# Dense attention: a third turn of probabilities and a value product between two pairs of score banks

## The edit

On all three engines quad 2 moves to between score banks 0 and 1 and banks 2 and 3. TensorE turns quad 2 and multiplies quad 0 there, then forms the other two banks, then the ahead task. ScalarE writes both remaining high halves before the first exponential. VectorE writes the low half of quad 2 between the maxima of banks 1 and 2, and the low half of quad 3, the row sum and the reciprocal before the ahead task's subtraction.

```diff
--- before.py
+++ after.py
@@ -583,11 +583,12 @@
                                                         start=(m, a, w) == (0, 0, 0), stop=(m, a) == (REP - 1, 1))
                     last.then_inc(s[DONE[kind]], 1)
 
-                def form_scores(g, u, i):
+                def form_scores(g, u, i, banks):
                     tile = TILES * g + i
                     if i == 0:
                         pe.wait_ge(s["qt_lo"], nth("QT", 1, g))
-                    for k, (lo, n) in enumerate(BANKS):
+                    for k in banks:
+                        lo, n = BANKS[k]
                         if i == 0:
                             pe.wait_ge(s["kt_lo"], nth("KT", k, g))
                         wait(pe, s["exp_done"], NB * (tile - 1) + k + 1)
@@ -627,14 +628,17 @@
                         turn_probs(tile, oi, 0)
                         turn_probs(tile, oi, 1)
                     if not last:
-                        form_scores(g, u, i)
+                        form_scores(g, u, i, (0, 1))
+                    if old:
+                        turn_probs(tile, oi, 2)
+                        apply_values(tile, oi, 0, og, opar)
+                    if not last:
+                        form_scores(g, u, i, (2, 3))
                     for x_ in ahead:
                         task(*x_, g, u)
                     if old:
-                        apply_values(tile, oi, 0, og, opar)
-                        turn_probs(tile, oi, 2)
+                        turn_probs(tile, oi, 3)
                         apply_values(tile, oi, 1, og, opar)
-                        turn_probs(tile, oi, 3)
                     for x_ in amid:
                         task(*x_, g, u)
                     if old:
@@ -780,11 +784,9 @@
                         task(*x_, g, u)
                     if old:
                         probs_high(tile - 1, oi, 2)
+                        probs_high(tile - 1, oi, 3)
                     if not last:
                         exponent(tile, i, 0)
-                    if old:
-                        probs_high(tile - 1, oi, 3)
-                    if not last:
                         exponent(tile, i, 1)
                     for x_ in amid:
                         task(*x_, g, u)
@@ -838,10 +840,13 @@
                                                                   ALU.mult, ALU.mult, accum_out=qss[:, n, q:q + 1])
                         last.then_inc(s["q_ss"], 1)
 
-                def row_max(tile, i):
-                    for k, (lo, n) in enumerate(BANKS):
+                def row_max(tile, i, banks):
+                    for k in banks:
+                        lo, n = BANKS[k]
                         dve.wait_ge(s["qk_done"], NB * tile + k + 1)
                         nc.vector.reduce_max(mx[:, i % 2, k:k + 1], scores[:, lo:lo + n], AX.X).then_inc(s["bank_max"], 1)
+
+                def row_top(tile, i):
                     dve.wait_ge(s["bank_max"], NB * tile + NB)
                     nc.vector.tensor_reduce(negmax[:, i % 4:i % 4 + 1], mx[:, i % 2, :], AX.X, ALU.max, negate=True).then_inc(s["negmax_ready"], 1)
 
@@ -865,13 +870,17 @@
                         probs_low(tile - 1, oi, 0)
                         probs_low(tile - 1, oi, 1)
                     if not last:
-                        row_max(tile, i)
+                        row_max(tile, i, (0, 1))
+                    if old:
+                        probs_low(tile - 1, oi, 2)
+                    if not last:
+                        row_max(tile, i, (2, 3))
+                        row_top(tile, i)
+                    if old:
+                        probs_low(tile - 1, oi, 3)
+                        row_sum(tile - 1, oi)
                     for x_ in ahead:
                         task(*x_, g, u)
-                    if old:
-                        row_sum(tile - 1, oi)
-                        probs_low(tile - 1, oi, 2)
-                        probs_low(tile - 1, oi, 3)
                     for kind, n in projected(i, prep):
                         raw_rows(kind, n, g + 1, 1 - u)
                     for x_ in amid + behind:
```

## The program it belongs to

```python
q = rms_norm(draft @ Wq.T); k = rms_norm(kv_in @ Wk.T); v = kv_in @ Wv.T
q, k = rope(q), rope(k)
scores = einsum('bhqd,bhkd->bhqk', q, k) * SCALE
probs = softmax(scores, axis=-1)
attn = einsum('bhqk,bhkd->bhqd', probs, v)
return attn @ Wo.T
```

## Where the time went without the edit

| what | value |
|---|---|
| time, median of 3 (lowest to highest) | 2024.64 us (2023.96 to 2026.19) |
| the profiled execution's own time | 2021.87 us |
| its span | 2019.7 us |
| mean granted TensorE clock | 0.921 |
| busy over the span: PE, DVE, ACT, POOL | 86%, 72%, 53%, 53% |
| from 250 to 1280 us (attention), PE busy | 987.57 us of 1030 us, clock 0.99 |
| there, idle of PE before L604 (turn), by issue | 16.6 us in 5 gaps |
| there, idle of PE before L555 (project), by L819 on DVE | 12.6 us in 13 gaps |
| L754, high half of a quad, ACT, mean of one | 572 ns, x512 |
| L857, low half of a quad, DVE, mean of one | 651 ns, x512 |
| L844, maximum of a score bank, DVE, mean of one | 632 ns, x512 |
| L760, exponential of a bank, ACT, mean of one | 653 ns, x512 |
| L735, copy of a KV task out of `aux`, ACT, idle before it, by PE | 83.3 us over x128 |
| sum of the four row sums (L850) and reciprocal (L852) in one slot | 0.15 and 0.17 us |

### Profiler output for the unedited kernel

The page is one execution under the profiler, slowest core; times in us unless marked ns, Lnnn a source line. Parts: engine busy times, 40 slices in busy tenths (PEclk is TensorE's granted clock), DMA queues, the critical chain, the costliest instruction groups (busy, mean ns, idle before and its releaser), DMA issues. The chain is left out here.

```text
span 2019.7 us, 44161 instructions
## 1 busy us (share of the span) xinstructions
PE 1746.2 (86%) x14532; PEld 1336.1 (66%) x14663; DVE 1457.1 (72%) x3945; ACT 1071.5 (53%) x2650; POOL 1079.1 (53%) x1636
## 2 busy tenths in 40 slices
PE   3347999999999999999999999994799999179997
PEld 3334788787787787777787778774455555037974
DVE  7736877876876876886876887862956676575646
ACT  3314666676676676675676676661223333064543
POOL 4512966775775775775775775710046665063110
PEclk9666999999999999999999999996899999685998
DMA  6691021021021022021021020144249887420100
GB/s 258 242 359 75 2 86 54 34 86 56 34 86 62 28 86 73 17 86 64 26 86 70 20 86 12 60 130 178 87 123 275 271 269 238 141 58 16 40 13 25
DMA packets 74760, 202.58 MB, mean 100 GB/s; under 512 B 9945, under 2 KB 40770, under 8 KB 71170
## 3 DMA queue, kind: packets, MB, share of 16 engines
q1 hardware_dynamic: 61346, 163.70, 23.8%
q0 software_dynamic: 9984, 30.42, 4.4%
q10 hardware_dynamic: 3168, 5.24, 0.7%
HBM read 161.67 MB, written 37.66 MB: 99 GB/s over the span
## 5 line engine op out<-in xcount | busy, mean ns | idle before, releaser
L857 DVE TENSOR_TENSOR att_pT<-att_pT 128x512 bf16<-128x512 f32 (+1 forms) x512 | 321.9, 651 | 197.3 <-ACT att_pT L754 194.6
L616 PE MATMUL att_out<-att_V,att_pT 128*128 128x128 bf16 x5760 | 385.9, 219 | 10.0 <-DVE att_pT L857 8.3
L754 ACT ACTIVATE att_pT<-att_pT 128x512 bf16<-128x512 f32 (+1 forms) x512 | 278.3, 572 | 199.6 <-PE att_pT L604 199.5
L616 PEld LDWEIGHTS att_out<-att_V,att_pT 128*128 128x128 bf16 x5760 | 350.2, 98 | 36.7 <-DVE att_pT L857 19.6
L760 ACT ACTIVATE att_prob<-att_scores,att_negmax 128x512 f32<-128x512 f32 (+1 forms) x512 | 329.6, 653 | 14.6 <-DVE att_negmax L846 13.4
L595 PE MATMUL att_scores<-att_K,att_Q 128*128 128x512 bf16 (+1 forms) x1408 | 300.3, 362 | 7.7 <-issue 1.3
L844 DVE TENSOR_REDUCE att_mx<-att_scores 128x1 f32<-128x512 f32 (+1 forms) x512 | 292.1, 632 | 2.9 <-PE att_scores L595 2.7
L604 PE MATMUL att_pT<-att_ident,att_prob 128*128 128x128 f32 x1920 | 277.9, 276 | 16.6 <-issue 16.6
L595 PEld LDWEIGHTS att_scores<-att_K,att_Q 128*128 128x128 bf16 x1536 | 152.5, 99 | 147.8 <-issue 9.1
L555 PE MATMUL att_aux<-att_wkv,att_kvT 128*128 128x256 bf16 x1440 | 187.9, 282 | 42.7 <-DMA att_kvT<-kv_s 21.1
L604 PEld LDWEIGHTS att_pT<-att_ident,att_prob 128*128 128x128 f32 x1920 | 211.2, 142 | 18.3 <-issue 17.5
(11 more groups left out here) (300 smaller groups left out, 3210.4 us busy)
## 6 DMA issues: line engine op xcount, KB each, us to landing
moe_wa<-in_wa_l SPq DMA_DIRECT2D x80, 480.0 KB
att_kvT<-kv_s SPq DMA_DIRECT2D x16, 1920.0 KB
att_tab<-tab_s SPq DMA_DIRECT2D x16, 960.0 KB, 12.1
att_wq<-wq_s SPq DMA_DIRECT2D x16, 512.0 KB
att_wo<-wo_s SPq DMA_DIRECT2D x16, 512.0 KB
kv_s<-prep_kvhl SPq DMA_DIRECT2D x4, 1920.0 KB
prep_kv<-in_ctx_l SPq DMA_DIRECT2D x4, 1664.0 KB, 8.8
moe_y<-y_s SPq DMA_DIRECT2D x8, 768.0 KB, 4.5
```

Of the source, the lines that this page charges most:

```text
L616: last = nc.tensor.matmul(out_ps[:, i % 2, :], pT[:, i % 2, a, k, :], V[:, par, k, w, :], start=(k, a, w) == (0, 0, 0), stop=(k, a) == (KT ...
L754: nc.scalar.activation(pT[:, i % 2, 0, 4 * j:4 * j + m, :], pT_ps[j % 2][:, 0:m, :], ACT.Copy).then_inc(s["pt_hi"], 1)
L857: nc.vector.tensor_tensor(pT[:, i % 2, 1, 4 * j:4 * j + m, :], pT_ps[j % 2][:, 0:m, :], pT[:, i % 2, 0, 4 * j:4 * j + m, :], ALU.subtract) ...
```

## On the chip

Change in run time: +16.9%.

The changed kernel takes 2363.29 us (median of 8 runs, 2360.17 to 2369.57), the kernel before 2022.8 us (8 runs, 2020.35 to 2026.19). The ratio is 1.1687, with a 95% interval of 1.1671 to 1.1702: 16.9% slower, 340.5 us.

What follows compares the result with a forecast made beforehand. The prediction took TensorE to bound the attention stage. It added 281 us of stalls and some 10 us of lower clock to 2024.6 us, giving about 2315 us, range 2250 to 2390.

Steps and rivals of the forecast that it cites:

- the chain: Ahead slots, after the transposes: ahead copy, both halves, two maxima, their maximum, last low half, sum, reciprocal, ahead subtraction: 5.28 us.
- TensorE bounds the stage: Attention stage, 250 to 1280 us: TensorE is busy 987.57 of 1030 us, so an order alone wins back little.
- A stall of 3.65 us in each slot with an ahead task: Before the middle task, TensorE waits for the auxiliary bank: 5.1 less 1.44 us, about 3.65 us per slot.
- 77 such stalls, 281 us: Slots with an ahead task, 45 with KT and 32 with AT, each wait about 3.65 us: 281 us in all.
- A fall of TensorE's clock, some 10 us: TensorE's granted clock may fall with its busy share, as in slices 30 to 40% busy: some 10 us more.
- Nothing lost in slots without an ahead task: There the low half delays maxima 0.65 us, exponentials gain 0.4 us, and ScalarE idles 0.65 us before a copy: no loss.

## Review

### Why the time came out so

**The main cause.** The change put VectorE's low half of the third quad in front of its last two row maxima, but left ScalarE's copy of the "ahead" task (an early task of the slot for the next or the last group) in front of the high half that this low half needs. TensorE makes the ahead task only after all four score banks. So in the slots with an ahead task the maxima, the last low half, the row sum and the subtraction that frees the shared PSUM bank all ran late, and TensorE stood some 3.46 us in front of its middle task. With ScalarE writing that high half ahead of that copy, the kernel took 2120.0 us (one run) in place of 2363.3: 243 of 340.5 us. With VectorE's subtraction moved ahead of the last low half as well it took 2048.1 us, another 72. With that second move alone it took 2286.4 us (one run), 77 less.

**Two terms.** With the gaps filled by useless matmuls, which leave the delay from the second value product to the middle task at 4.29 us, the kernel took 2261.4 us, and the clock in the filled slot was 1.00. So the delay by itself is 238 us over the kernel before (2261.4 - 2023.2), and the lower clock after the gaps is 102 us (2363.3 - 2261.4). The busy and idle time of TensorE in the two profiles split nearly the same way: 112 us more busy, 232 us more idle.

**Point by point.**

- The forecast was 2315 us, 2250 to 2390, and slower with a chance of 0.94. It came to 2363.3 us. The direction, the place and the chain were right.
- TensorE bounds the stage, so an order alone can win little: it held. With ScalarE's high half and VectorE's subtraction both moved forward and TensorE's new order kept, the kernel was still 1.26% slower than before.
- A stall of 3.65 us in each slot with an ahead task: the forecast had the middle task start 5.1 us after the ahead transposes begin, and took off 1.44 us of other work that stands there anyway. In one such slot of the changed kernel it started 5.06 us after them (615.21 to 620.27), and TensorE idled 3.46 us. With the clock held up by the filling matmuls, a slot of that kind took 13.21 us from turn to turn, against 9.58 us before: 3.63 us. Chain and size were right for this kind of slot.
- 77 such stalls, 281 us: this term was too large, 238 us measured. The forecast took one slot for all 77, and the kernel before had waits of its own in some of the others, which the new stall swallowed. In the slot below with the attention output turned ahead (526.40) its middle task started 4.05 us after the ahead transposes (530.45), not 2.55, with a wait of 1.26 us. By TensorE's rows, from turn to turn and with the clock up, slots of the five kinds grew on the mean by 3.7 us (slot 1), 3.6 (slot 4), 2.2 (slot 5), 3.5 (slot 6) and 3.1 us (slot 7). The forecast had seen 12.6 us of such waits and did not subtract them.
- A fall of TensorE's clock, some 10 us: this is the term that was mis-sized, by a factor of ten. It measured 102 us. The forecast read the clock as something that goes with the mean busy share of a stage, from the slices of 30 to 40% busy at the start, where it said that 0.6 was granted. The page of the kernel before does not bear that out: its first slice, with 3 tenths busy, has 0.9, and the fourth, with 7 tenths, has 0.6.

```profile
PE   3347999999999999999999999994799999179997
...
PEclk9666999999999999999999999996899999685998
```

The clock goes with what TensorE did just before. Rows of the kernel before showed that, on PE:

```profile
474.84 1.37 PE L604 MATMUL att_pT<-att_ident,att_prob 128*128 128x128 f32 x8 [3.45 <-issue]
476.42 3.54 PE L595 MATMUL att_scores<-att_K,att_Q 128*128 128x512 bf16 x11 [0.22 <-issue]
...
526.40 0.60 PE L575 MATMUL att_aux<-att_ident,att_attn 128*128 128x128 f32 x4
...
530.45 0.83 PE L555 MATMUL att_aux<-att_wkv,att_kvT 128*128 128x256 bf16 x6 [1.26 <-DVE att_aT L819]
...
625.69 1.96 PE L604 MATMUL att_pT<-att_ident,att_prob 128*128 128x128 f32 x8 [3.23 <-issue]
627.87 2.91 PE L595 MATMUL att_scores<-att_K,att_Q 128*128 128x512 bf16 x11 [0.22 <-issue]
```

After 3.45 us of idling at the turn of a loop, the next eight transposes took 1.37 us and the next eleven score matmuls 3.54 us; after 3.23 us they took 1.96 and 2.91 us, where 1.04 and 2.30 us are usual. After 1.26 us of idling, six matmuls took 0.83 us, which is their full speed. A forecast that makes 77 gaps of 3.5 us has to add what such a gap costs: by these rows about 1.5 us each (0.33 + 1.24 and 0.92 + 0.61), 116 us in all. The other three gaps of this kind in that trace (3.13 to 3.41 us) cost 1.3 to 2.7 us.
- The two wrong terms of the sum had opposite signs (43 us too many, 92 us too few), so the total was only 48 us short. That is luck in part: with the stalls at 281 us right and the clock alone missed, the time would have come to some 2407 us, above the range.
- Nothing lost in slots without an ahead task: it held, 9.12 us from turn to turn before and after in two of the three such slots of a group.

The Trainium skill, "TensorE: Matmul & The Clock Gate", section "What's actually happening", says that the array's clock is set by how busy the array has been of late, and has only the two levels of 1.2 and 2.4 GHz. The trace agrees: in the changed kernel 0.69 was granted in the 5.45 us after a gap and 1.00 in the window that follows, and 12 matmuls that take 1.47 us otherwise took 2.58 us after the gap that ended at 587.18.

### What to carry to other kernels

When one piece of work is moved ahead on one engine, look on every other engine for what stands in front of the step that it needs, and where the thing in front comes from. Here a copy that waits for the end of TensorE's block stood in front of a half whose operand had been ready for 2.7 us. An order change has to move the whole chain, producer and consumers, or it turns a slack order into a wait.

When the engine that bounds a stage gets a gap, ask twice: what the gap takes, less the waits that it swallows, and what the engine's clock does after it, from rows of the same trace that stand behind gaps of that length.

### What the runs showed of the hardware

- More work made the kernel faster: 2280 matmuls whose result nobody reads took 101.9 us off 2363.3 us, since they stood where TensorE would have idled.
- Waits of TensorE for the auxiliary bank, and the clock granted in the 5 us after each (attention stage, 240 to 1690 us): after waits of 3.4 to 3.7 us in the changed kernel it was below 1.00 in 67 of 73. With only VectorE's subtraction moved forward the waits were 2.7 to 3.0 us, and it was below 1.00 after 53 of 73. With only ScalarE's high half moved forward they were 1.5 to 1.8 us, and it was 1.00 after 70 of 73; two of the other three ran into a gap of 3.12 or 2.74 us at a loop's turn.
- It was not the same after equal gaps: after 3.45 us at 684.50 in the changed kernel 12 matmuls took 1.49 us, after 3.48 us at 587.18 they took 2.58 us. Why equal gaps differ was not tried.
